# A graph kernel on one Trainium2 core: blocks of nodes by remainder, first ranks of all blocks at once, and the edge records read back in two pieces

## The diff under test

A node's block is now its remainder by 25 and its place in the block the quotient (before: block the quotient by 125, place the remainder), so that partition p holds nodes 25p to 25p + 24, and all loads and stores of node tables use rows `(p b)` in place of `(b p)`. The ranks of the first 33 columns (before 44) are found for all 25 blocks in six instructions. ScalarE and not VectorE clears the tile `records`. The table of records is no longer read back in the ordering stage: GIN reads it in two pieces, the first of 32 tiles, and the work on the edge logits and the base of GIN stands behind the eighth group on VectorE and TensorE. The senders are read as floats from the records, without a tile of their own. The stores of the equivariant and attention tables and of the output change as that of the GAT table does.

```diff
@@ -35,7 +35,7 @@
 FIRST_FILLS = 28
-RANKED = (4 * FILL, 20 * FILL, COLUMNS)
+RANKED = (3 * FILL, 20 * FILL, COLUMNS)
...
@@ -274,20 +275,19 @@
 def count_blocks(m, dve, chain, ranks, work):
-    chain(dve.tensor_scalar(work.quotient[:, :], ranks.key[:, :], 1.0 / LANES, None, ALU.mult))
-    chain(dve.tensor_copy(work.block[:, :], work.quotient[:, :]))
-    chain(dve.scalar_tensor_tensor(work.remainder[:, :], work.block[:, :], -float(LANES), ranks.key[:, :], ALU.mult,
-                                   ALU.add))
-    chain(dve.scalar_tensor_tensor(work.block[:, :], work.remainder[:, :], 0.0, work.block[:, :], ALU.is_ge, ALU.add))
-    chain(dve.scalar_tensor_tensor(work.block[:, :], work.remainder[:, :], float(LANES), work.block[:, :], ALU.is_ge,
-                                   ALU.add))
+    place = ranks.place[:, :]
+    chain(dve.tensor_scalar(work.quotient[:, :], ranks.key[:, :], 1.0 / BLOCKS, None, ALU.mult))
+    chain(dve.tensor_copy(place, work.quotient[:, :]))
+    chain(dve.scalar_tensor_tensor(work.remainder[:, :], place, -float(BLOCKS), ranks.key[:, :], ALU.mult, ALU.add))
+    chain(dve.scalar_tensor_tensor(place, work.remainder[:, :], 0.0, place, ALU.is_ge, ALU.add))
+    chain(dve.scalar_tensor_tensor(place, work.remainder[:, :], float(BLOCKS), place, ALU.is_ge, ALU.add))
+    chain(dve.scalar_tensor_tensor(work.block[:, :], place, -float(BLOCKS), ranks.key[:, :], ALU.mult, ALU.add))
+    for lanes in (slice(TAIL, 2 * TAIL), slice(2 * TAIL, SLOTS)):
+        chain(dve.memset(work.block[lanes, LANE_COLUMNS:], 1.0))
     for b in range(BLOCKS):
-        chain(dve.scalar_tensor_tensor(work.inside[:, :], work.block[:, :], float(b + 1), work.ones[:, :],
+        chain(dve.scalar_tensor_tensor(work.inside[:, :], work.block[:, :], float(b - BLOCKS), work.ones[:, :],
                                        ALU.is_equal, ALU.mult, accum_out=ranks.own[:, b:b + 1]))
     dve.sem_inc(ranks.counts_ready, 1)
-    chain(dve.scalar_tensor_tensor(ranks.place[:, :], work.block[:, :], -float(LANES), ranks.key[:, :], ALU.mult,
-                                   ALU.add))
-    chain(dve.tensor_scalar(ranks.place[:, :], ranks.place[:, :], float(LANES + 1), None, ALU.add))
...
@@ -303,13 +303,29 @@
     chain(dve.tensor_tensor(work.base[:, :], work.base[:, :], ranks.sums[:, 0:BLOCKS], ALU.add))
+def rank_first_columns(m, dve, chain, work, high):
+
+
+    here = slice(0, high)
+    shape = [SLOTS, BLOCKS, high]
+    match, inside, goes_on = (t.rearrange("p (b c) -> p b c", b=BLOCKS)
+                              for t in (work.first_match, work.first_count, work.goes_on))
+    chain(dve.tensor_tensor(match, work.block[:, here].unsqueeze(1).to_broadcast(shape),
+                            work.block_ids[:, :].unsqueeze(2).to_broadcast(shape), ALU.is_equal))
+    chain(dve.tensor_tensor_scan(work.first_count, work.goes_on, work.first_match, 0.0, ALU.mult, ALU.add))
+    chain(dve.tensor_tensor(inside, inside, work.base[:, :].unsqueeze(2).to_broadcast(shape), ALU.add))
+    chain(dve.tensor_copy(work.base[:, :], inside[:, :, high - 1]))
+    chain(dve.tensor_tensor(inside, inside, match, ALU.mult))
+    chain(dve.tensor_reduce(work.position[:, here], inside.rearrange("p b c -> p c b"), AX.X, ALU.add))
+
+
 def rank_columns(m, dve, chain, work, low, high):
 
 
     here = slice(low, high)
     for b in range(BLOCKS):
         base = work.base[:, b:b + 1]
-        chain(dve.tensor_scalar(work.match[:, here], work.block[:, here], float(b + 1), None, ALU.is_equal))
+        chain(dve.tensor_scalar(work.match[:, here], work.block[:, here], float(b - BLOCKS), None, ALU.is_equal))
...
@@ -359,7 +375,12 @@
         spread = ph.psum("spread", [SLOTS, 2, 2, 512])
-        work.match = spread[:, :, :, :].rearrange("p v h t -> p (v h t)")[:, 0:COLUMNS]
+        flat = spread[:, :, :, :].rearrange("p v h t -> p (v h t)")
+        first = BLOCKS * RANKED[0]
+        work.match, work.first_match = flat[:, 0:COLUMNS], flat[:, 0:first]
+        spare = tile_hot[:, :, :].rearrange("p s t -> p (s t)").bitcast(F32)
+        work.first_count, work.goes_on = spare[:, 0:first], spare[:, first:2 * first]
+        work.block_ids = sbuf("block_ids", [SLOTS, BLOCKS])
         ramp_bank = ph.psum("ramp_bank", [128, 512])
         halves = ramp_bank[:, 0:TILES // 2].bitcast(F16)
         tile_ramp, slot_ramp = halves[:, 0:TILES], halves[:, 0:SLOTS]
@@ -382,6 +403,9 @@
 
         @block.scalar
         def _(act):
+            act.activation(m.record[:, :, :].rearrange("p t w -> p (t w)"),
+                           m.lane[:, :].to_broadcast([SLOTS, TILES * RECORD]), ACT.Identity, scale=0.0)\
+                .then_inc(cleared, 1)
...
@@ -448,17 +472,16 @@
                 sp.wait_ge(scattered[s], sum(16 * FILL if k < FILLS else 16 for k in range(s, FILLS + 1, FILL_RING)))
-            sp.dma_start(m.record[:, :, :].rearrange("p t w -> p (t w)"),
-                         table.rearrange("(p t) w -> p (t w)", p=SLOTS)).then_inc(table_in, 16)
-            sp.wait_ge(table_in, 16)
 
         @block.vector
         def _(dve):
             chain = Chain(dve, step)
             dve.memset(receivers.key_int[:, LANE_COLUMNS:], NODES).then_inc(padded, 1)
             dve.memset(senders.key_int[:, LANE_COLUMNS:], NODES).then_inc(padded, 1)
-            dve.memset(m.record[:, :, :], 0.0).then_inc(cleared, 1)
             chain(dve.memset(work.ones[:, :], 1.0))
+            chain(dve.memset(work.goes_on, 1.0))
+            chain(dve.memset(work.goes_on.rearrange("p (b c) -> p b c", b=BLOCKS)[:, :, 0:1], 0.0))
+            chain(dve.tensor_scalar(work.block_ids[:, :], m.ramp[:, 0:BLOCKS], -float(BLOCKS), None, ALU.add))
...
@@ -470,7 +493,10 @@
                 here = slice(low, high)
-                rank_columns(m, dve, chain, work, low, high)
+                if low == 0:
+                    rank_first_columns(m, dve, chain, work, high)
+                else:
+                    rank_columns(m, dve, chain, work, low, high)
...
@@ -522,8 +548,6 @@
                                     nowhere[:, :].rearrange("p (h t) -> p h t", h=2), ALU.add))
-            dve.wait_ge(table_in, 16)
-            chain(dve.tensor_copy(m.sender[:, :], m.record[:, :, 0]))
...
@@ -755,14 +780,18 @@
         def _(sp):
+            edges = m.edges_by_receiver.rearrange("(p t) w -> p (t w)", p=SLOTS)
+            records = m.record[:, :, :].rearrange("p t w -> p (t w)")
+            first = DEEP * GROUP * RECORD
+            sp.dma_start(records[:, 0:first], edges[:, 0:first]).then_inc(first_records, 16)
+            sp.dma_start(records[:, first:], edges[:, first:]).then_inc(other_records, 16)
             logits.load(sp)
-            for tile, source in ((m.x[:, :, :], table.rearrange("(b p) f -> p b f", p=LANES)), (m.gin_w[:, 0, :], w1),
+            for tile, source in ((m.x[:, :, :], table.rearrange("(p b) f -> p b f", p=LANES)), (m.gin_w[:, 0, :], w1),
                                  (m.gin_w[:, 1, :], w2), (m.gin_b1[:, :], b1.rearrange("(n a) -> n a", a=1)),
                                  (b2_t[:, :], row_of(b2, LANES)), (m.gin_gamma[:, :], row_of(gamma, LANES)),
                                  (m.gin_beta[:, :], row_of(beta, LANES)), (m.gin_eps[:, :], row_of(eps, LANES))):
                 sp.dma_start(tile, source).then_inc(loaded, 16)
-            with nc.allow_non_contiguous_dma("the species of nodes, 12 KB, nodes of a block on partitions"):
-                sp.dma_start(m.species[:, :], species.rearrange("(b p) -> p b", p=LANES)).then_inc(loaded, 16)
+            sp.dma_start(m.species[:, :], species.rearrange("(p b) -> p b", p=LANES)).then_inc(loaded, 16)
...
@@ -773,7 +802,14 @@
             act.sem_inc(index_ready, CREDIT)
-            in_steps(act, GROUPS, [(0, index_stage(act, m, index, m.sender, gathered, index_ready))], DEEP)
+            act.wait_ge(first_records, 16)
+
+            def wait_others(k, s, used):
+                if isinstance(k, int) and k == DEEP - 1:
+                    act.wait_ge(other_records, 16)
+
+            in_steps(act, GROUPS, [(0, index_stage(act, m, index, m.sender, gathered, index_ready)), (0, wait_others)],
+                     DEEP)
...
@@ -783,7 +819,6 @@
             pe.sem_inc(summed, CREDIT)
-            logits.pe(pe)
...
@@ -793,7 +828,11 @@
                     .then_inc(summed, 1)
-            in_steps(pe, GROUPS, [(0, sum_tiles)], DEEP)
+            def spread_logits(k, s, used):
+                if isinstance(k, int) and k == DEEP - 1:
+                    logits.pe(pe)
+
+            in_steps(pe, GROUPS, [(0, sum_tiles), (0, spread_logits)], DEEP)
...
@@ -802,18 +841,25 @@
             dve.wait_ge(ramp_ready, 1)
-            logits.dve(dve)
-            chain = Chain(dve, base_step)
-            dve.wait_ge(loaded, 16 * 9)
-            chain(dve.tensor_scalar(m.gin_eps[:, :], m.gin_eps[:, :], 1.0, None, ALU.add))
-            chain(dve.tensor_tensor(m.base[:, :, :], m.x[:, :, :], per_column(b2_t[:, :]), ALU.add))
+
```

(31 more changed lines are left out.)

## The computation

```python
N, E, D = 3125, 100000, 128
# GIN: plain sums over the edges
agg = segment_sum(h[src], dst, N)
z = relu(((1 + eps) * h + agg) @ W1 + b1) @ W2 + b2
h = relu(layernorm(z + h) * gamma + beta)
# equivariant layer: messages from s1[src], v1[src] and edge_attr_4, edge_attr_8, summed by dst
# attention: softmax over the edges of a node, 8 heads, values summed
# GAT, three times: alpha = leaky_relu(al_s[src] + al_d[dst] + al_e(edge_attr_3)), softmax by dst
out = segment_sum(h[src] * coef[:, None], dst, N) + bias   # and batch norm
```

## Baseline

| what | us |
|---|---|
| median of three executions | 7844.62 |
| lowest, highest | 7831.98, 7846.37 |
| profiled execution, its own time | 7834.1 |
| its span | 7832.7 |
| GpSimd busy | 5516.2 (70%) |
| VectorE busy | 5471.2 (70%) |
| TensorE busy | 5384.8 (69%) |
| gathers of the three GAT layers, GpSimd busy, 2496 | 2355.5 |
| gathers of GIN, GpSimd busy, 832 | 793.4 |
| VectorE's wait for the records, at the end of the ordering | 134.8 |
| GpSimd's wait for the ordering, before its first scatter | 75.85 |

### Profiler output for the unedited kernel

The page is one execution under the profiler, slowest core; times in us unless marked ns, Lnnn a source line. Parts: engine busy times, 40 slices in busy tenths (PEclk is TensorE's granted clock), DMA queues, the critical chain, the costliest instruction groups (busy, mean ns, idle before and its releaser), DMA issues. The chain is left out here.

```text
span 7832.7 us, 155559 instructions
## 1 busy us (share of the span) xinstructions
PE 5384.8 (69%) x27545; PEld 4284.5 (55%) x27546; DVE 5471.2 (70%) x17465; ACT 2231.8 (28%) x9077; POOL 5516.2 (70%) x5788
## 2 busy tenths in 40 slices
PE   0199804444478888866666488888688887677786
PEld 0044403333344444555555478788577777577775
DVE  9999922222278888766666677777677787677776
ACT  0188700000021111122222233333333333333333
POOL 4777767777757777557777477777477776577774
PEclk9999955555578888889999777777678787687777
DMA  1000021111111111133333222222122222122221
GB/s 74 6 7 7 7 69 53 53 53 52 52 42 51 51 51 51 42 95 105 105 105 105 70 54 53 53 53 53 43 54 54 54 54 51 47 54 54 54 54 41
DMA packets 230853, 428.88 MB, mean 55 GB/s; under 512 B 99094, under 2 KB 136307, under 8 KB 229747
## 3 DMA queue, kind: packets, MB, share of 16 engines
q0 software_dynamic: 198080, 391.01, 18.8%
q1 hardware_dynamic: 32291, 31.52, 1.3%
q10 hardware_dynamic: 144, 3.41, 0.1%
HBM read 401.07 MB, written 24.49 MB: 54 GB/s over the span
## 5 line engine op out<-in xcount | busy, mean ns | idle before, releaser
L567 POOL DMA_INDIRECT gat_rows<-gat_table,gat_index x2496 | 2355.5, 944 | 979.8 <-issue 694.9
L567 POOL DMA_INDIRECT attention_rows<-attention_table,attention_index x832 | 786.2, 945 | 346.6 <-issue 251.8
L567 POOL DMA_INDIRECT equivariant_rows<-equivariant_table,equivariant_index x832 | 809.5, 973 | 309.9 <-issue 249.9
L567 POOL DMA_INDIRECT gin_rows<-in_x,gin_index x832 | 793.4, 954 | 275.4 <-issue 252.9
L629 PE MATMUL gat_sums<-gat_rows,gat_weighted 128*125 128x129 f32 x4992 | 971.8, 357 | 21.1 <-DVE gat_weighted L2110 10.8
L374 POOL DMA_INDIRECT edges_by_receiver<-record,index x781 | 762.1, 976 | 313.7 <-issue 236.9
L629 PEld LDWEIGHTS gat_sums<-gat_rows,gat_weighted 128*125 128x125 f32 x4992 | 874.2, 261 | 90.9 <-DVE gat_weighted L2110 87.5
L1991 PE MATMUL gat_turned_bank<-ident,gat_other 128*125 128x128 f32 x2496 | 545.5, 352 | 541.6 <-DVE gat_other L2039 540.5
L629 PE MATMUL gin_sums<-gin_rows,gin_onehot 128*125 128x128 f32 x1664 | 422.7, 433 | 594.5 <-DMA gin_rows<-in_x,gin_index 575.0
L2007 PEld LDWEIGHTS gat_terms_bank<-node_terms,gat_turned 125*128 125x128 f32 x4992 | 777.4, 237 | 0.0
L2007 PE MATMUL gat_terms_bank<-node_terms,gat_turned 125*128 (+1 forms) x4992 | 734.5, 269 | 0.0
(11 more groups left out here) (377 smaller groups left out, 10622.9 us busy)
## 6 DMA issues: line engine op xcount, KB each, us to landing
gat_rows<-gat_table,gat_index POOLq DMA_INDIRECT x2496
gin_rows<-in_x,gin_index POOLq DMA_INDIRECT x832, 2.5
equivariant_rows<-equivariant_table,equivariant_index POOLq DMA_INDIRECT x832, 2.5
attention_rows<-attention_table,attention_index POOLq DMA_INDIRECT x832
edges_by_receiver<-record,index POOLq DMA_INDIRECT x782, 2.1
records<-edges_by_receiver SPq DMA_DIRECT2D x1, 6656.0 KB
gat_table<-h SPq DMA_DIRECT2D x12, 380.9 KB
edges_by_receiver<-records SPq DMA_DIRECT2D x1, 3328.0 KB, 18.7
```

Source lines behind the costliest of these rows:

```text
L567: pool.indirect_dma_start(out=rows[:, j, :], out_offset=None, in_=table, in_offset=bass.IndirectOffsetOnAxis(ap=index[:, j:j + 1], axis=0))\
```

## Forecast, written ahead of the run

GpSimd's 782 back-to-back scatters bound the ordering stage, then the records' reload delays GIN's gathers. Start 27 us, boundary 14 and stores 4 sum to 45 us saved: 7844.6 to 7800 us, range 7778 to 7822.

## Measured

The kernel needs nearly the same time, 0.49% less.

The changed kernel took 7805.9 us (median of five executions, 7803.03 to 7809.41) against 7846.07 us for the kernel before on the same chip (five executions, 7831.98 to 7846.93). The ratio is 0.9951, with a 95% interval of 0.9938 to 0.9964: 40 us less by the medians, and 28 to 49 us less by the interval.

A forecast was written before the change was run, and what follows sets the result against it.

The forecast's parts named there:

- Bound of the stage: Ordering stage: its end moves with the first scatter, at 80.98 us, as GpSimd's 782 scatters go back to back.
- VectorE freed of the clearing, 10 us: Start: without the clearing memset of 11.15 us, VectorE's first cast moves from 19.35 to near 9.5 us, 10 us saved.
- First ranks in six instructions, 19 us: Ahead of the first scatter: six instructions on 825 elements take 6.5 us in all, 19 us saved.
- A stall of 1 us, because only 33 columns are ranked ahead of the first scatter: Ordering stage: 42 us of scatters against about 42 us for the next ranks, costing a stall of 1 us.
- Boundary, 14 us: From reload's issue to GIN's first gather: 21.0 us become 6.5 with a first piece of 256 KB, 14 us saved.
- The work on the edge logits, moved behind the eighth group, is covered: GIN: the logit work moves behind the eighth group, where the ring of gathers covers it; no size given.
- Longer runs in stores, 4 us: Ends of table stores and of the output: longer contiguous runs save about 4 us, an allowance.
- The rival, scatters that memory takes worse: Ordering stage: scatters go from 1.28 to 1.37 us, costing 70 us, ending at 7870; slower by over 0.2%: chance 0.03.

## Review

### Why the prediction was right, and where it missed

The main cause is that GpSimd's 782 scatters, which go back to back at 1.28 us each and set the end of the ordering stage, start 27.9 us earlier (53.04 in place of 80.98 us). With everything ahead of the first scatter put back as before, and the rest of the change kept, the kernel took 0.9985 of the time before; the whole change took 0.9951 (40 us by the medians). So 27 us hang on the start by these ratios, uncertain by some 13 us. Two kernels on one chip, one with the late start, one with the early start and a boundary that is 3.7 us shorter, took 7823.77 and 7797.33 us: 26.4 us apart, some 23 of them by the start.

- **Bound of the stage: right.** The forecast said that the stage moves with its first scatter. With the first ranks alone put back, the first scatter came 18.5 us later and the first gather of GIN 20.0 us; with the clearing alone put back on VectorE, 11.6 and 10.9 us. Nothing made up for it within the ordering stage.
- **VectorE freed of the clearing, 10 us: right.** Its first cast moved from 19.35 to 9.14 us. ScalarE did the clearing in 11.30 us, and the zeros were not waited for.
- **First ranks in six instructions, 19 us: right.** From the first rank to the first scatter passed 9.0 us in place of 27.4. The six took 6.9 us, where the forecast had 6.5: the reduction over blocks, which reads with a stride, took 1.62 us, and a plain pass over 825 elements 1.02 us. The Trainium skill, Perfetto Trace Analysis, section Optimizing Scalar/DVE Operations, says that Scalar and Vector instructions carry an overhead each and that grouping work into larger ones can improve throughput where the engine is saturated; the trace agrees, with 100 instructions on 44 columns in some 25 us against six on up to 825 elements in 6.9.
- **A stall of 1 us, because only 33 columns are ranked ahead of the first scatter: did not come.** GpSimd waited for nothing but its own issue between the first scatter and the last. The scatters as a whole took 1 us longer all the same; over the traces of all kernels they took 1000 to 1004 us, first to last.
- **Boundary, 14 us: the term that was mis-sized.** Reading the records back in two pieces, the first of 256 KB, gave 7 to 8 us. The forecast took 6.5 us for a barrier, 4 us of landing and the index, as if the next stage could begin when the scatters had landed. The landing was no more than forecast: the first piece lands 2.7 us and the first gather starts 3.8 us behind its issue. What was missing is the drain: GpSimd's drain at the end of the stage holds all engines until 9.1 us after its last scatter, so the reload is issued 10.4 us behind that scatter (before: 1.2 us). In the kernel before, the same drain ran beside the reload of 18 us and did not show. With one reload in the old place, the first gather stood 21.3 us behind the last scatter; with two pieces in GIN, 14.3; with the two pieces issued beside the drain, 10.6, and the drain ended 9.1 us behind the last scatter in that run too. What it waits for in these 9 us no run shows: the sync engine had seen every scatter landed 1.2 us after the last one.
- **The work on the edge logits, moved behind the eighth group, is covered: right.** In GIN, behind its first gather, no wait of GpSimd's was longer than the 0.3 us that lie between any two of its gathers.
- **Longer runs in stores, 4 us: right in size, and with some luck.** The term was an allowance with no row behind it. With the old layout put back, the node stages took 355.4 us as before, with the new one 349.6 (350.0 to 352.0 in five other traces): 3.4 to 5.8 us. The gain lies in issuing, not in the landing: the wait for the last landing of the attention table rose from 5.9 to 14.0 us while its seven stores were issued within 17.2 us in place of 27.2. The preparation of the counts in the new layout is 0.7 us longer.
- **The rival, scatters that memory takes worse: did not come.** A scatter took 1.28 us in both kernels; the 1.37 us of the rival would have cost 70 us.

The sum of the forecast was 45 us; the measured gain is 40 by the medians. With the terms as the traces have them it is 27.9 - 1.1 + 7.9 + 5.8 = 40.5 us, where 7.9 is the difference of the waits ahead of the first gather (14.27 against the 22.19 us of before). That this meets the medians so closely is in part luck: the two profiled executions differ by 29.7 us, because their message stages differ by 10.7 us the other way (6382.7 against 6372.0). The change touches these stages only by their start, the layout of nodes and the place of the logit work in GIN, and the spread over six other kernels with almost the same code there was as large, 6372.1 to 6388.7 us. But both traces whose scatters start late (81 us) have 6372 us and all six whose scatters start earlier have 6377 to 6389. So most of the 10.7 us may be chance, and it is not excluded that some microseconds of the early start are given back there; on the one chip where two such kernels can be compared, 5.8 of 32.2 us were missing in the time.

### What to carry to other kernels

Where one engine's queue runs back to back to the end of a stage, everything ahead of its first instruction is on the path at full price, and work moved to an engine that is idle there (a clearing) or gathered into few wide instructions (ranks for all blocks) comes back one for one at the end of that stage. Whether all of it arrives in the total is a question for the runs. Before pricing a boundary, look at what each engine does at the end of its stage beside the wait that ends last: a drain that hides behind a transfer today becomes the bound when the transfer is made short, and it caps the gain (here at 7 to 8 of 14 us). And when two traces differ in stages that the change doesn't touch, see first how far these stages vary over runs of one code, and whether they vary with what was changed ahead of them.

### What the runs showed of the hardware that was not expected

- GpSimd's drain at the end of the stage of scatters ended 9.1 us behind its last scatter in all eight traces (9.13 us in each), with 24.15 to 24.19 us from its start, whether a reload ran beside it or not. It starts while scatters are still going on: in the changed kernel at 1040.2 us, 15.0 us before the last one ended. Behind GIN's gathers, in the changed kernel, it took 18.19 us and ended 3.3 us behind the last gather; behind the attention layer's it ended 8.6 us behind, in every trace too.
- Stores with runs of several rows were issued faster, and the wait for the last landing grew (7.6 to 10.5 us for the output, 5.9 to 14.0 for the attention table).
- ScalarE cleared a tile of 128x13312 numbers in 11.30 us, VectorE in 11.15: the two engines cost the same here, so only which of them is idle matters.
